# Two attention blocks with relative positions on one core: places of the image transfers, of the last head's stack fills and of the maximum pieces

**Profiler page.** How to read it: one execution, slowest core, us unless ns; L and a number is a source line. 1 busy time by engine, 2 the same in 40 slices (tenths; PEclk the granted TensorE clock), 3 DMA queues, 4 the chain that set the end, 5 groups by cost and what they waited for, 6 DMA issues and landing times.

```text
span 4128.8 us, 79364 instructions
## 1 busy us (share of the span) xinstructions
PE 3720.1 (90%) x24532; PEld 1922.5 (47%) x24532; DVE 2662.6 (64%) x4612; ACT 1888.0 (46%) x3423; POOL 832.1 (20%) x396
## 2 busy tenths in 40 slices
PE   3899999999989998999989999899999999989998
PEld 2444445444444544445445444444445445444544
DVE  4666665666656666666666666666666666656665
ACT  0244444454444444444444444445444544444443
POOL 3122121212211221122112111221122112211221
PEclk7799999999999999999999999999999999999999
DMA  5344543455344444544444344444543454345444
GB/s 135 88 112 112 142 121 104 109 144 131 97 125 123 124 113 117 135 119 106 129 125 123 99 129 125 115 112 125 141 112 104 127 132 125 100 130 127 111 118 102
DMA packets 201853, 492.31 MB, mean 119 GB/s; under 512 B 61029, under 2 KB 102021, under 8 KB 191589
## 3 DMA queue, kind: packets, MB, share of 16 engines
q10 hardware_dynamic: 116012, 329.75, 31.5%
q1 hardware_dynamic: 85376, 156.84, 14.1%
HBM read 202.86 MB, written 193.97 MB: 96 GB/s over the span
## 4 chain that ended last, share of the span: by engine, by line
PE 62%; DVE 9%; DMA 6%; issue 6%; ACT 6%; ACTq 5%; POOL 4%; SPq 2%; POOLq 0%; DVEq 0%
PE ps_u L1033 15%; PE ps_m L997 15%; PE ps_s L1023 12%; PE ps_m L988 9%; DVE mx L768 7%; PE ps_m L951 4%; ACT probs L663 3%; DMA qs<-d_h 3%; PE ps_m L1052 2%; DMA qm<-rel_a 2%; PE ps_m L960 2%; POOL qx L482 2%; POOL rel_b L480 2%; ACTq L563 2%; ACT rel_b L545 1%
## 5 line engine op out<-in xcount | busy, mean ns | idle before, releaser
L768 DVE TENSOR_REDUCE mx<-ps_m 128x1 f32<-128x512 f32 x3136 | 2004.7, 684 | 1151.8 <-PE ps_m L997 1143.6
L663 ACT ACTIVATE probs<-ps_s 128x512 f32<-128x512 f32 x3072 | 1684.0, 599 | 1375.9 <-PE ps_s L1023 961.4
L1023 PE MATMUL ps_s<-qs,ks 128*128 128x512 f32 x3072 | 1290.6, 454 | 148.5 <-ACT probs L663 95.9
L997 PE MATMUL ps_m<-km,qm 80*128 80x512 f32 x3136 | 1229.6, 445 | 103.7 <-ACT rel_b L545 33.2
L1023 PEld LDWEIGHTS ps_s<-qs,ks 128*128 128x128 f32 x3072 | 568.3, 191 | 785.2 <-ACT probs L663 446.1
L1033 PE MATMUL ps_u<-probs,vv 128*32 128x512 f32 x6176 | 851.3, 624 | 27.1 <-DVE att L865 26.2
L997 PEld LDWEIGHTS ps_m<-km,qm 80*128 80x128 f32 x3136 | 584.3, 195 | 617.3 <-DVE mx L768 231.3
L988 PE MATMUL ps_m<-qx,tab 128*128 128x32 bf16 x9600 | 458.0, 206 | 39.9 <-POOL qx L482 34.9
L988 PEld LDWEIGHTS ps_m<-qx,tab 128*128 128x128 bf16 x9600 | 406.8, 105 | 153.5 <-issue 91.5
L480 POOL TENSOR_TENSOR rel_b<-qk,qx 64x1024 f32<-64x1024 f32 x50 | 121.5, 2429 | 1635.7 <-DVE qx L751 1635.7
L493 POOL TENSOR_TENSOR rel_a<-rel_b,zero 128x1024 fp32r<-128x1024 f32 x100 | 189.3, 1893 | 981.7 <-ACT rel_b L545 981.7
(11 more groups left out here) (86 smaller groups left out, 1229.3 us busy)
## 6 DMA issues: line engine op xcount, KB each, us to landing
qm<-rel_a SPq DMA_DIRECT2D x398, 128.0 KB, 3.5
qs<-d_w ACTq DMA_DIRECT2D x196, 256.0 KB
qs<-d_h SPq DMA_DIRECT2D x1344, 32.0 KB
ks<-d_k ACTq DMA_DIRECT2D x98, 384.0 KB
qs<-d_q ACTq DMA_DIRECT2D x98, 384.0 KB
d_q<-qk_a ACTq DMA_DIRECT2D x98, 256.0 KB, 3.4
d_k<-qk_a ACTq DMA_DIRECT2D x98, 256.0 KB, 4.3
d_w<-rel_a ACTq DMA_DIRECT2D x49, 512.0 KB, 3.1
```

The lines of the kernel that those rows point to most:

```text
L663: nc.scalar.activation(probs[:, unit % RING, HALF * step:HALF * step + HALF], ps_s[n % BANKS][:], ACT.Exp).then_inc(exp_done, 1)
L768: nc.vector.tensor_reduce(mx[:, j, n // 2, n % 2:n % 2 + 1], bank[no % BANKS][:], AX.X, ALU.max).then_inc(free[no % BANKS], 1)
L997: nc.tensor.matmul(dst[:], qm[0:M_ROWS, j, P * (n // 2):P * (n // 2) + P], km[0:M_ROWS, j, HALF * (n % 2):HALF * (n % 2) + HALF], start=Tr ...
L1023: nc.tensor.matmul(ps_s[n % BANKS][:], ks[p][:, j, P * c:P * c + P], qs[p][:, j, cols], start=True, stop=True).then_inc(scores_ready, 1)
```

**Starting point.**

- time, median of 3 runs: 4133.16 us (4131.93 to 4139.16)
- the profiled execution's own time: 4130.51 us
- its span in the profile: 4128.8 us
- granted TensorE clock, mean over the span: 0.963
- busy: TensorE (PE) / its weight loads (PEld): 3720.1 us (90%) / 1922.5 us (47%)
- busy: VectorE (DVE) / ScalarE (ACT) / GpSimd (POOL): 2662.6 us (64%) / 1888.0 us (46%) / 832.1 us (20%)
- DMA, mean over the span: 119 GB/s

**Computes.**

```python
def attention_layer(x, w_qkv, b_qkv, w_proj, b_proj, rel_pos_h, rel_pos_w):
    N, H, W, C = x.shape            # 8, 32, 32, 192; 12 heads of hd = 16
    qkv = _gn(x).reshape(N, H * W, C) @ w_qkv + b_qkv
    q, k, v = ...                   # each [N * 12, H * W, 16]
    attn = einsum('bqd,bkd->bqk', q, k) * hd ** -0.5
    bias_h = einsum('nhwc,hkc->nhwk', q4, r_h)
    bias_w = einsum('nhwc,wkc->nhwk', q4, r_w)
    attn = attn + bias_h[..., :, None] + bias_w[..., None, :]
    attn = softmax(attn, axis=-1)
    out = (attn @ v)                # heads put together again: [N, H, W, C]
    return x + out @ w_proj + b_proj
```

**Modification.**

- The row maxima: behind a score step stands at most one max piece (two before), behind a unit's third step at most two (three before).
- The fills of the last head's stack go from ahead of the group's first unit to units 4 (`qk`) and 6 (`rel`).
- In every third group the store of the finished image is issued at unit 20 (23 before), and the load of the next image into the same buffer at unit 25 (28 before).

```diff
@@ place_pieces
         coming = pe[n + 1] if n + 1 < last else 0
-        room = 2 + (n % 3 == 2)
+        room = 1 + (n % 3 == 2)
         while rest and held and (rest[0][0] == "turn" or n == last - 1 or room and work + 0.35 < rate * (t + coming)):
             kind, arg = rest.pop(0)
             room -= kind == "max"
@@ sync queue, loop
                     group, p = i * GPR + s, (s + 1) % 2
-                    place_m_qk(HPG - 1)
-                    place_m_rel(HPG - 1)
                     for u in range(UNITS):
...
-                        if u == 28 and s % GPI == 0:
+                        if u == 25 and s % GPI == 0:
                             image = 2 * i + s // GPI
                             old = xtok[(s // GPI + 1) % 2]
...
                         for turned in range(HPG):
                             if u == PLACE_AT[s][turned]:
                                 place_max(turned, p, BODY_NO[s, ("turn", turned)], i)
+                        if u == 4:
+                            place_m_qk(HPG - 1)
+                        if u == 6:
+                            place_m_rel(HPG - 1)
                         for turned in range(HPG - 1):
                             if u == PLACE_AT[s][turned] + MQ_AFTER[turned]:
                                 sp.wait_ge(qka_ready, group + 3)
@@ scalar queue, bulk
-                if u == 23 and s % GPI == 0:
+                if u == 20 and s % GPI == 0:
                     read(act, BODY_NO[s, ("proj", 2)], i)
                     act.dma_start(o_img[bass.ds((2 * i + s // GPI + B - 1) % B, 1)][0],
                                   xtok[(s // GPI + 1) % 2][:]).then_inc(x_stored, 16)
```

**Effect.** New time over old: 0.9892, so faster.

| | before | after |
|---|---|---|
| time, median | 4136.16 us (4131.93 to 4148.4, 4 runs) | 4093.82 us (4081.0 to 4105.13, 4 runs) |
| the profiled execution's own time | 4130.51 us | 4086.66 us |
| its span in the profile | 4128.8 us | 4084.9 us |
| granted TensorE clock, mean over the span | 0.963 | 0.960 |

The ratio is 0.9892, with a 95% interval of 0.9851 to 0.9932: about 42 us less.

What follows compares the result with a forecast made beforehand. TensorE was taken to pace the kernel, busy 90% of the span. The terms summed as 4133 - 28 - 4 + 3 - 3, about 4101 us, with a range of 4074 to 4132 us.

Steps and rivals of the forecast that it cites:

- The stall behind the load: At 16 image exchanges, maximum products (L997) wait for their stack; with the load three units sooner, all 28.5 us should go.
- The fills moved away from the group's start: Last head's fills at units 4 and 6 free a group's first slice loads: 4 of 15.1 us saved, 3 lost.
- The counter-term of 3 us: Moved fills run beside transfers of the next group's data: 3 us lost, a guess that no row prices.
- The smaller room: Moves reductions of 0.684 us apart, removes none; of TensorE's 15.1 us direct waits for them, 3 us saved.
- The way to a slower kernel: Maxima pile up at group ends: two more uncovered in 49 groups cost 67 us, near 4172 us; chance of slower 0.10.
- the largest term: TensorE's wait for the maximum products' stack at image exchanges: 28.5 us in 16 waits, all forecast to go.

**Why the forecast held in its sum, and not in its terms.**

**The main cause.** In each of 16 groups before the change, the load of the next image (768 KB, or 786,432 bytes) was issued just ahead of the fills of head 0's stack. The last of these fills then landed 5.8 us after its issue at the median, and not 3.2 us as in the other groups, and the next group's first maximum product waited about 1.8 us for it, 28.5 us in all. The change removes these waits; the others move by more than that but nearly cancel, so that idle time falls by 26.3 of the 43.9 us of span. Moving only the image transfers three units sooner took 54 us off (ratio 0.987, 0.983 to 0.991); cutting only the load's data to an eighth took off 50 us. The last head's fills at units 4 and 6 then gave part back: with the image transfers sooner and the smaller room (one maximum piece at most behind a score step) but the fills left in place, the kernel took 4053.9 us, 82 us less than before, and with the fills moved too 4093.8 us, 42 less.

**The other 17.6 us** are shorter busy time of TensorE with the same products, and the clock explains little of them. Behind 14 of the 16 waits TensorE's granted clock fell to 1.2 GHz for 3.4 or 6.8 us. With only the image transfers moved, part of that came back as time: the mean granted clock rose from 0.960 (14 executions) to 0.966 (4). In the whole change it did not: half-clock stretches went from the ends of the image groups to other places, above all to those ends at which four maxima now stand together, and in the steady part (240 to 4050 us) they sum to 191.1 us before and after. With busy time at half clock counted half (an estimate from the clock's records), TensorE is busy 3597 to 3598 us in the two kernels that have the stall, 3586 to 3591 us in the three without the stall and with the wider room, and 3580 to 3584 us in the four with the smaller room. So some 9 us of busy time go with the stall and some 6 with the smaller room; by what mechanism is not shown.

**The stall behind the load** was said to go, for 28 us. The mechanism is right and its term is mis-sized: removing it alone brought 54 us, of which 28.5 are the waits. The forecast counted the idle time and left out the slower products behind it, although the timeline of before showed the product at the end of the stall with 0.79 us where its median is 0.40.

**The fills moved away from the group's start** were forecast at 4 us saved and 3 us lost. This step failed. Alone they cost 14 us (ratio 1.0041, 1.0017 to 1.0064); beside the smaller room 49 us, beside both other parts 40. Alone they did shorten the wait for slices, by 9 us, but lengthened the wait for exponentials by 18 us; beside the smaller room slices came late at unit 11, five units behind the last moved fill (5.5 to 21.7 us of waiting in all). The counter-term of 3 us rested on no row.

**The smaller room** was forecast at 3 us saved, since it removes no reduction. This step failed as well: alone it took 75 us off (ratio 0.983, 0.979 to 0.986). The forecast looked only at waits for VectorE, which in fact grew, from 15.1 to 32.0 us for the reductions and from 10.7 to 38.1 us for the last of a head. The gain lay elsewhere: spread pieces waited 25 us less for ScalarE's copies out of the shared banks and 19 us less for exponentials, and the same placement, which also sets when stack fills are issued, removed the image stall. Since the image transfers remove that stall too, the two do not add up: 54 and 75 apart, 82 together.

**The way to a slower kernel** was that maxima pile up at a group's end. They do, in every third group: there four stand at the last step that may hold any, and TensorE waits 1.1 us for the last reduction. Over the run the wait for a head's last reduction comes 49 times and not 17 and is 27 us longer in total, not the 67 us of that rival. Its other cost is that 13 of these 16 group ends now have a half-clock stretch, which the rival did not price either.

So 4101 us against 4093.8 measured is a right cause of the largest term and a right direction, but the closeness is luck: gains that were not foreseen (shorter waits for banks and exponentials, shorter busy time) and a loss that was not foreseen (the fills) nearly cancelled. Why the fills cost so much more beside the smaller room is shown only as longer waits for slices and exponentials and more half-clock time; which transfers collide was not isolated.

**What to carry to other kernels.**

A large transfer issued just ahead of a small one that an engine waits for delays the small one, here from 3.2 to 5.8 us until it lands: look at what stands ahead in the queue, and check by shrinking its data alone. Price a stall of TensorE with the slower products behind it, not as idle time only, and then look at the whole run's half-clock time, since such stretches can turn up elsewhere. And when a change has several parts, time them apart and in pairs: here two parts removed the same stall, and the third cost 40 us that the sum concealed.

**What the runs showed of the hardware.**

An idle time of TensorE of 2.0 us was followed by a granted clock of 0.57 over the next eight microseconds. Over a run, 14 of 16 such waits, of 0.9 to 3.1 us, had a half-clock stretch beside them, of 3.4 or 6.8 us. With the stall removed by the image transfers alone, all half-clock time of the steady part fell from 191.1 to 170.7 us, and the busy time of the same 24532 products by 19.1 us. The effect can move: with the smaller room alone, image groups end without such a stretch, but 14 of 16 ends of the groups that follow them by one show it, where four maxima now stand at the last step that may hold any (by the placement) and the wait for the last reduction is longest, 1.1 us.

A 128 KB fill that was issued about 2.5 us behind a 768 KB load on the same queue landed after 5.8 us at the median of 16, and after 3.2 us in the groups without a load; with the load cut to 96 KB it took 3.4 us.
